# Ten node rows side by side in each partition, and the softmax division behind its transpose, in a two-layer graph network

**Profiler page.** One profiled execution on the slowest core, in us unless ns is written; L12 is line 12 of the kernel. 1 busy time (PEld: TensorE's weight loads), 2 busy tenths in 40 slices (PEclk: granted clock), 3 DMA queues, 4 the chain that ended last, 5 costly groups with the idle time before them and its releaser, 6 DMA issues. The chain is left out here.

```text
span 1735.0 us, 37007 instructions
## 1 busy us (share of the span) xinstructions
PE 1499.1 (86%) x12125; PEld 1381.3 (80%) x12126; DVE 1351.0 (78%) x3849; ACT 1008.3 (58%) x2472; POOL 981.2 (57%) x1020
## 2 busy tenths in 40 slices
PE   4776787759999999999999993799999999999996
PEld 3565666648888888888888883799999898998996
DVE  6878787729999999999999995466666666666663
ACT  4564667655565566556665540566666666666663
POOL 0110000047777777777777730777777777777773
PEclk9898999989999999999999996899999999999998
DMA  6776787664766767667666642666666666666662
GB/s 182 222 224 216 239 259 239 209 186 135 195 174 183 190 175 195 174 174 190 166 190 175 170 116 57 157 168 169 164 168 160 162 161 164 168 159 166 165 161 60
DMA packets 341529, 303.11 MB, mean 175 GB/s; under 512 B 103000, under 2 KB 306990, under 8 KB 336336
## 3 DMA queue, kind: packets, MB, share of 16 engines
q1 hardware_dynamic: 300439, 200.81, 42.2%
q0 software_dynamic: 40896, 99.90, 21.9%
HBM read 196.84 MB, written 103.72 MB: 173 GB/s over the span
## 5 line engine op out<-in xcount | busy, mean ns | idle before, releaser
L674 POOL DMA_INDIRECT sb_kv<-kv_rows,sb_src_all x500 | 496.0, 992 | 420.3 <-DMA kv_rows<-sb_kv 261.2
L701 POOL DMA_INDIRECT sb_kv<-x_rows,sb_src_all x500 | 473.2, 946 | 217.8 <-issue 144.8
L1450 ACT ACTIVATE sb_hn<-sb_xn 100x128 f32<-100x128 f32 x500 | 240.9, 482 | 263.6 <-DMA sb_kv<-x_rows,sb_src_all 152.7
L1163 DVE COPY sb_hT<-ps_b 128x400 f32<-128x400 f32 x250 | 143.0, 572 | 142.8 <-PE ps_b L1725 141.2
L1378 ACT ACTIVATE sb_hn<-sb_xn,sb_nstat 100x128 f32<-100x128 f32 x500 | 231.4, 495 | 15.2 <-DMA sb_xn<-in_x 15.2
L1453 ACT ACTIVATE sb_vw<-sb_kv 128x128 f32<-128x128 f32 x500 | 239.4, 479 | 0.0
L1525 PE MATMUL ps_b<-sb_w,sb_memberT 128*125 128x256 f32 x800 | 212.5, 407 | 9.8 <-DVE sb_kv L776 9.7
L1739 PE MATMUL ps_b<-sb_w,sb_hT 128*100 128x128 f32 x1000 | 195.5, 276 | 2.3
L1400 ACT COPY sb_memberT<-ps_b 100x512 f32<-100x512 f32 x150 | 75.8, 506 | 208.0 <-PE ps_b L1626 208.0
L1741 PE MATMUL ps_b<-sb_weaug,sb_memberT 66*100 66x128 f32 x1000 | 191.9, 272 | 0.0
L1740 PE MATMUL ps_b<-sb_w,sb_hT 128*100 128x128 f32 x1000 | 190.4, 272 | 0.0
(11 more groups left out here) (156 smaller groups left out, 3187.1 us busy)
## 6 DMA issues: line engine op xcount, KB each, us to landing
kv_rows<-sb_kv SPq DMA_DIRECT2D x40, 1120.0 KB
x_rows<-sb_xo SPq DMA_DIRECT2D x25, 1015.6 KB
sb_xn<-x_rows SPq DMA_DIRECT2D x250, 101.6 KB
sb_xn<-in_x SPq DMA_DIRECT2D x250, 100.0 KB
out_rows<-sb_xo SPq DMA_DIRECT2D x50, 500.0 KB
sb_kv<-in_edge_attr SPq DMA_DIRECT2D x500, 32.0 KB
sb_kv<-in_x SPq DMA_DIRECT2D x28, 560.0 KB
sb_kv<-kv_rows,sb_src_all POOLq DMA_INDIRECT x500
```

What stands on the lines that cost most here:

```text
L674: pool.indirect_dma_start(out=kvs[:, k % 4, t, :], out_offset=None, in_=kv_rows, in_offset=bass.IndirectOffsetOnAxis(ap=src_all[:, n:n + 1 ...
L701: pool.indirect_dma_start(out=xs1[:, k % 4, t, :], out_offset=None, in_=x1, in_offset=bass.IndirectOffsetOnAxis(ap=src_all[:, n:n + 1], ax ...
L1163: dve.tensor_copy(haT[:, n % 4, :, :, :], banks[n % 2][:, 0:4 * NODES].rearrange("c (t h n) -> c t h n", t=2, h=2)).then_inc(R.ha_sb, 1)
L1450: nc.scalar.activation(hn1[:, t, :], xn1[:, k % 4, t, 0:D], ACT.Relu, scale=xn1[:, k % 4, t, D:D + 1], bias=xn1[:, k % 4, t, D + 1:XW]).th ...
```

**Starting point.**

- median of 3 runs: 1737.46 us (1735.97 to 1740.61)
- profiled execution, and its span: 1736.76 us, 1735.0 us
- busy over the span: PE, DVE, ACT, POOL: 1499.1, 1351.0, 1008.3, 981.2 us
- busy from 500 to 800 us (attention): PE, DVE, ACT, POOL: 282.10, 292.41, 177.91, 227.91 us
- busy from 1120 to 1400 us (messages): PE, DVE, ACT, POOL: 265.05, 185.60, 177.02, 211.76 us
- granted TensorE clock, 500 to 800 and 1020 to 1080 us: 1.00 and 0.80
- DMA packets, and of them under 2 KB: 341529, 306990

**Reference program.**

```python
def attention(h, edge_index, ...):           # 4 heads of 32 channels
    q = (h @ Wq + bq).reshape(n, H, C)       # k and v alike
    src, dst = edge_index                    # 50000 edges, sorted by dst
    alpha = einsum('ehc,ehc->eh', q[dst], k[src]) / sqrt(C)
    ea = exp(alpha - segment_max(alpha, dst)[dst])
    alpha = ea / (segment_sum(ea, dst)[dst] + 1e-16)
    out = segment_sum(v[src] * alpha[:, :, None], dst)
    return out + (h @ Wskip + bskip)

def message(h, senders, receivers, edge_features, ...):
    h_self, h_send = split(h @ W_kernel + W_bias, 2)
    send = h_send[senders] + (edge_features @ We_kernel + We_bias)
    send = send * clip(in_degree[receivers], 1)
    return h_self + segment_sum(send, receivers)

h = relu(layernorm(x))                       # x: 50000 nodes x 128, f32
x = x + attention(h, (src, dst), ...)
h = relu(layernorm(x))
x = x + message(h, src, dst, edge_attr, ...)
```

**Modification.** The host lays the rows of x out by batch, partition and tile, so that the ten rows of a partition are one run of 5,120 bytes (5,200 in x1), and turns the output back. Loads and stores of node rows become one DMA each; sources are renumbered on VectorE in the table stage and written to a new edge list; the statistics of x are read back straight into place in place of being turned by TensorE. In the softmax, the exponentials `er` and sums `tot` (40 x 128) are turned by TensorE, and the addition, reciprocal and product then run on 128 x 40; the third piece of the scores moves ahead of them. The orders of TensorE's and ScalarE's steps stay.

```diff
             def stats_in(g):
                 sp.wait_ge(stat_out[g], 16)
-                sp.wait_ge(idx_all, 3)
...
+                    sp.dma_start(nstat[:, B * first:B * last, :].rearrange("p (b t) s -> p b (t s)", t=B),
+                                 stat_rows[GROUP * first:GROUP * last, :].rearrange("(b p t) s -> p b (t s)",
+                                                                                     p=NODES, t=B)
...
-            def nodes(k, j):
...
+            def nodes(k):
+                wait(sp, A.xo, 3 * (k - 4))
...
+                rows = x[GROUP * k:GROUP * (k + 1), :].rearrange("(p t) c -> p t c", t=B)
+                sp.dma_start(xn[:, k % 5, :, :], rows).then_inc(A.xn[k % 5], 16)
...
-                rows = x1[2 * B * NODES * m:2 * B * NODES * (m + 1), :].rearrange("(t n) c -> n t c", n=NODES)
+                rows = x1[2 * GROUP * m:2 * GROUP * (m + 1), :].rearrange("(s p t) c -> p s (t c)", s=2, t=B)
...
-                rows = out[B * NODES * k:B * NODES * (k + 1), :].rearrange("(t n) c -> n t c", n=NODES)
+                rows = out[GROUP * k:GROUP * (k + 1), :].rearrange("(p t) c -> p t c", t=B)
...
+            def renumber_sources():
+                dve.wait_ge(list_step, 3)
+                dve.tensor_copy(src_num, all_e[:, 0::2]).then_inc(renumber, 1)
...
+                elif n == 5:
+                    dve.wait_ge(A.wT, k + 1)
...
-                    ins = dve.tensor_scalar(tot_e[:], tot[:], 1e-16, None, ALU.add)
+                    ins = dve.tensor_scalar(tot_e[:], banks[5][:, WIN + BH:WIN + 2 * BH], 1e-16, None, ALU.add)
                 elif n == 6:
                     ins = dve.reciprocal(rtot[:], tot_e[:])
                 else:
-                    wait(dve, A.wT, k)
-                    ins = dve.tensor_tensor(wr[:], er[:], rtot[:], ALU.mult)
+                    ins = dve.tensor_tensor(wcol[:], banks[5][:, WIN:WIN + BH], rtot[:], ALU.mult)
...
                 stats(7)
+                if this:
+                    scores(k, 2)
+                stats(8)
                 if prev:
                     soft_step(k - 1, 5)
...
-                stats(10)
-                if this:
-                    scores(k, 2)
...
             def turn_alpha(k):
                 pe.wait_ge(A.alpha, k + 1)
-                wait(pe, A.vw, k)
+                wait(pe, A.soft, N_SOFT * (k - 1) + 3)
...
             def turn_weights(k):
-                pe.wait_ge(A.soft, N_SOFT * (k + 1))
-                nc.tensor.transpose(banks[5][:, 0:BH], wr[:], ident[0:BH, 0:BH]).then_inc(A.wT, 1)
+                pe.wait_ge(A.soft, N_SOFT * k + 5)
+                nc.tensor.transpose(banks[5][:, WIN:WIN + BH], er[:], ident[0:BH, 0:BH])
+                nc.tensor.transpose(banks[5][:, WIN + BH:WIN + 2 * BH], tot[:], ident[0:BH, 0:BH]).then_inc(A.wT, 1)
```

More of the change, by code:

```diff
@@ L22 @@
 BH = B * HEADS
+GROUP = B * NODES
+STAT_SPANS = ((0, 12), (12, 25), (25, 37), (37, BATCHES))
+HALF_UP = 12582912.0
 EPS = 1e-5
@@ L87, in build @@
     seg_rows = nc.dram_tensor("seg_rows", (TILES, SEG), F32, kind="Internal").ap()
+    edge_rows = nc.dram_tensor("edge_rows", (E, 2), I32, kind="Internal").ap()
     starts_dram = nc.dram_tensor("window_starts", (2 * TG, ROWS), I32, kind="Internal").ap()
@@ L146, in build @@
         tot = sb("tot", [BH, WIN])
-        tot_e = sb("tot_e", [BH, WIN])
-        rtot = sb("rtot", [BH, WIN])
-        wr = sb("wr", [BH, WIN])
+        tot_e = sb("tot_e", [128, BH])
+        rtot = sb("rtot", [128, BH])
+        wcol = sb("wcol", [128, BH])
         st = sb("st", [128, 2, 2 * B, 6])
@@ L158, in build @@
         nwt = sb("nwt", [128, 2, 2 * B])
-        nstat = sb("nstat", [NODES, 2, TILES])
+        nstat = sb("nstat", [NODES, TILES, 2])
         pstat = sb("pstat", [ROWS, PB * B, 2])
@@ L207, in build @@
         long_count = sb("long_count", [1, 1], I32)
+        tile_row = sb("tile_row", [1, TILES], I32)
         next_long = sb("next_long", [1, TILES], I32)
@@ L217, in build @@
         fresh = mem_raw[0:ROWS, 2100:2100 + TG * (WIN + 1)].rearrange("r (g e) -> r g e", g=TG)
-        stat_t = prod_raw[0:ROWS, 0:TG * 2 * NODES].rearrange("r (g n s) -> r g n s", g=TG, s=2)
+        src_num = vw_raw[0:ROWS, 0:EROWS]
+        src_part = vw_raw[0:ROWS, EROWS:2 * EROWS]
+        src_tile = vw_raw[0:ROWS, 2 * EROWS:3 * EROWS]
+        src_group = hn_raw[0:ROWS, 0:EROWS]
         def xp(b):
@@ L293, in build @@
         stat_in = [sem(f"stat_in{g}") for g in range(TG)]
-        stat_turned = sem("stat_turned")
-        stat_ready = sem("stat_ready")
+        renumber = sem("renumber")
+        edges_out = sem("edges_out")
         ones_set = sem("ones_set")
@@ L449, in stats_in, with edges_back @@
                 sp.wait_ge(stat_out[g], 16)
-                sp.wait_ge(idx_all, 3)
-                nodes = stat_rows[ROWS * NODES * g:ROWS * NODES * (g + 1), :]
-                sp.dma_start(stat_t[:, g, :, :], nodes.rearrange("(r n) s -> r n s", n=NODES)).then_inc(stat_in[g], 16)
+                first, last = STAT_SPANS[g]
+                with nc.allow_non_contiguous_dma(reason="80 bytes a run, once"):
+                    sp.dma_start(nstat[:, B * first:B * last, :].rearrange("p (b t) s -> p b (t s)", t=B),
+                                 stat_rows[GROUP * first:GROUP * last, :].rearrange("(b p t) s -> p b (t s)",
+                                                                                     p=NODES, t=B)
+                                 ).then_inc(stat_in[g], 16)
+            def edges_back():
+                sp.wait_ge(renumber, 10)
+                sp.dma_start(edge_rows.rearrange("(r c) two -> r (c two)", c=EROWS), all_e).then_inc(edges_out, 16)
             for b in range(2):
@@ L502, in _ @@
                 table_store(b)
+                if b == 4:
+                    edges_back()
                 if b == 10:
@@ L506, in _ @@
                     stats_out(b // 10 - 1)
-                if b == 21:
+                if b == 12:
                     stats_in(0)
@@ L510, in _ @@
                     stats_in(1)
-                if b == 31:
+                if b == 32:
                     stats_in(2)
@@ L517, in _ @@
             stats_in(3)
-            def nodes(k, j):
[L520 to L536, removed]
+            def nodes(k):
+                wait(sp, A.xo, 3 * (k - 4))
+                if k == 0:
+                    sp.wait_ge(list_step, 13)
+                rows = x[GROUP * k:GROUP * (k + 1), :].rearrange("(p t) c -> p t c", t=B)
+                sp.dma_start(xn[:, k % 5, :, :], rows).then_inc(A.xn[k % 5], 16)
             def segments(k):
@@ L546, in store @@
                 sp.wait_ge(A.stat, STAT_STEPS * (m + 1))
-                rows = x1[2 * B * NODES * m:2 * B * NODES * (m + 1), :].rearrange("(t n) c -> n t c", n=NODES)
+                rows = x1[2 * GROUP * m:2 * GROUP * (m + 1), :].rearrange("(s p t) c -> p s (t c)", s=2, t=B)
                 slots = slice(2 * (m % 2), 2 * (m % 2) + 2)
-                sp.dma_start(rows, xo[:, slots, :, :].rearrange("n s t c -> n (s t) c")).then_inc(A.stored[m % 2], 16)
+                sp.dma_start(rows, xo[:, slots, :, :].rearrange("n s t c -> n s (t c)")).then_inc(A.stored[m % 2], 16)
             def window_registers(k):
@@ L557, in _ @@
             for k in range(4):
-                for j in range(5):
-                    nodes(k, j)
+                nodes(k)
             for k in range(2):
@@ L564, in _, with tile_rows @@
                     first_windows = window_registers(0)
[L565 to L572, removed]
+                if k >= 1 and real(k + 1):
+                    segments(k + 1)
+                if k >= 3 and k % 2 == 1:
+                    store((k - 3) // 2)
+                if real(k + 4):
+                    nodes(k + 4)
+            def tile_rows(table, tile):
+                first = sp.value_load(tile_row[0:1, bass.ds(tile, 1)], min_val=0, max_val=N - GROUP + B - 1)
+                return table[bass.ds(first, NODES, step=B), :]
             def long_rows(S, table, width):
@@ L578, in before @@
                     sp.sem_inc(S.go, 1)
-                    sp.dma_start(lt_xn[:, 0:width], table[bass.ds(tile * NODES, NODES), :]).then_inc(S.rows, 16)
+                    sp.dma_start(lt_xn[:, 0:width], tile_rows(table, tile)).then_inc(S.rows, 16)
                 return before
@@ L586, in chunk @@
                     sp.sem_inc(S.go, 1)
-                    sp.dma_start(chunk_e[:], edges[bass.ds(c * ROWS, ROWS), :]).then_inc(S.edges, 16)
+                    sp.dma_start(chunk_e[:], edge_rows[bass.ds(c * ROWS, ROWS), :]).then_inc(S.edges, 16)
                     if S is S1:
@@ L595, in after @@
                     sp.sem_inc(S.go, 1)
-                    sp.dma_start(to[bass.ds(tile * NODES, NODES), :], lt_xo[:, 0:width]).then_inc(S.stored, 16)
+                    sp.dma_start(tile_rows(to, tile), lt_xo[:, 0:width]).then_inc(S.stored, 16)
                     sp.wait_ge(S.stored, i * 16)
```

(91 more changed lines are left out.)

**Predicted.** The prediction took a loop between TensorE's turn and VectorE's sums in attention to bound the step: 1737 + 29 (loop) - 8 (stores) = 1758 us, said as 1754 because some growth may hide; range 1726 to 1768 us.

**Effect.** Slower: a run takes 2.0% more time than it did.

The changed kernel takes 1776.03 us (median of 8 runs, 1769.96 to 1778.9); the kernel before, run beside it, 1740.4 us. The ratio is 1.0201, interval 1.0181 to 1.0222: slower by 35.6 us. The profiled execution took 1774.01 us, its span 1772.1 us.

The account below looks back on a forecast made before the run.

Parts of the forecast that it names:

- The loop: Attention: turn, weigh, head sums, members, sums, 8.6 us of TensorE; two steps grow by 1.2 us, about 29 us over 49.
- the rival reading: Attention: VectorE's total sets the step, 0.45 us a step less; with 8 us, about 1707 us; chance of faster 0.21.
- The row layout: Node rows: large descriptors gain only at exposed stores, some 8 us less together; prefetched node loads gain nothing.
- the two exposed stores: Last store before the first message gather at 1083.50 and last output store: some 8 us less together.
- the renumbering: Renumbering the sources: costs about 2 us, roughly balanced by the removed statistics turns.
- one cost the forecast put at nothing: Message stage: paced by GpSimd's gathers, 1.25 us apart; no cost of large rows was counted there.
- The last shading: Whole kernel: some of the loop's growth may hide, so the sum of 1758 us was lowered to 1754.
- the layout's term: The row layout's part of the sum: 8 us less, from the exposed stores.
- The message stage: After attention: paced by GpSimd's gathers, 1.25 us apart.

**Why the direction was right and the time wrong.**

**Main cause.** TensorE and VectorE close a loop in attention: TensorE turns the softmax weights, VectorE weighs the values by them, TensorE sums over the edges, VectorE adds those sums to the node rows, which frees the bank that TensorE needs on its way to the next turn. The change moved the division from beside this loop into it. Before, VectorE divided while TensorE still projected queries, and TensorE's turn found the weights nearly ready. After, VectorE has the denominators of the softmax early, waits 1.5 us a step until TensorE reaches the turn in its queue, and only then divides, 0.73 us less work but 0.97 us more between the turn and the weighing (1.26 us for 0.29). TensorE waits for what follows: from 500 to 800 us 21.0 us in 21 steps for the bank that VectorE frees, 12.3 us in 22 before. The step grew by 0.64 us, 31.5 us in 49 steps. With the softmax part alone the kernel took 1766.9 us beside 1740.8; with the row layout alone 1747.0; with all of the change, but the turn moved ahead of 1.1 us of TensorE's own work, 1729.4 for 1776.0.

**The loop, forecast as about 0.95 us more behind each turn, less a 0.70 us wait every second step, 29 us in all.** Right in mechanism and close in size: 0.97 us measured in one step and 0.92 us on average of all 50, 31.5 us over 49 steps in the changed kernel's trace, 28.9 in that of the softmax alone, 26.1 us by its medians. That the sum came so close is in part luck: the 0.70 us was the longest of eleven such waits from 500 to 800 us, which took 4.9 us together, 0.45 us each. With 0.45 us the same sum gives 35.5 us, so a few us of the growth did hide.

**VectorE's busy share as the sign of what sets the step** was the rival reading, by which the kernel would have ended at 1707 us. VectorE was busy 292.41 of 300 us before and 264.03 after, and the kernel is slower. Busy time taken off the fullest engine was worth nothing here, since it was put behind a handoff that this engine has to wait for.

**The row layout, forecast to give some 8 us by the two exposed stores, with the renumbering, put at 2 us, about balanced.** This is the step that failed: with the row layout alone the kernel took 1747.0 us beside 1740.8, 6.2 us more. The stores gave less. From the last store of x1 to the first message gather it was 12.2 us (1071.28 to 1083.50) with runs of 520 bytes and is 10.4 us (1106.86 to 1117.23) with runs of 5,200. These are SyncE's lines of the last two stores, before and changed (start, duration; their ends are the times above):

```profile
1046.80 24.48 SPq L549 DMA_DIRECT2D x_rows<-sb_xo  x2
...
1086.87 19.99 SPq L554 DMA_DIRECT2D x_rows<-sb_xo  x2
```

From the last sums to the end it is 14.2 us before (1720.80 to 1735.0) and 14.0 after (1758.09 to 1772.1). So large runs gave 2 us, not 8. The Trainium skill, DMA: Bandwidth & Descriptors, in Specifications, puts the smallest transfer for full rate at 512 bytes; the rows of before, at 512 and 520 bytes, were already there, and the small gain agrees with that.

The renumbering costs more: 4.2 us where it stands, not 2. From the second to the third store of keys and values in the table stage 14.07 us pass (43.65 to 57.72) for 9.86 before (41.16 to 51.02); it is 14.06 us with the row layout alone and 9.86 with the softmax alone. How much of that is left at the end of the table stage is open: with the softmax alone, whose table stage is unchanged, the first turn also came at 401.6 us for 395.8, so the executions differ there by as much.

And one cost the forecast put at nothing. With the large rows ScalarE waits longer in the message stage for gathered rows to land, from 1400 to 1690 us 4.4 us on average for 2.4 (before, then changed; us in total, times, longest):

```profile
ACT sb_hn L1450 <- DMA sb_kv<-x_rows,sb_src_all: 54.3, 23, 3.8
...
ACT sb_hn L1467 <- DMA sb_kv<-x_rows,sb_src_all: 91.4, 21, 6.1
```

With the softmax alone it is 45.8 us in 23 waits, with the row layout alone 46.9 us in 16. The gathers leave at the same pace, but from the last of them to the end it is 3 us more in each of the three kernels with the new layout (29.9 to 31.1 us for 27.1 in both with the old). That the late gathers cause these 3 us was not shown. So of the 14 us between 8 us less, as forecast, and 6.2 us more, as measured, the stores account for 6 and the end for 3; the rest is not settled.

**The last shading.** The terms summed to 1758 us, and 4 us were taken off because some of the growth might hide. In the changed kernel's trace the loop grew by 31.5 us, more than the 29 of the sum. Forecast was 16.5 us over the 1737.5 known then, measured 35.6: about 14 us of the difference are the layout's term (+6.2 for -8), 4 the shading. The two halves of the change, measured alone, make 26.1 + 6.2 = 32.3 of the 35.6 us; the 3.3 us left are within the intervals of the three.

**The message stage** was forecast not to move, being paced by GpSimd's gathers, 1.25 us apart. It didn't: 499 intervals took 624.4 us before and 624.8 after.

**What to carry to other kernels.**

Before moving work across a handoff, close the loop: from the fixed place of one engine's instruction in its queue, through what the other engine must then do, back to what frees the first. Work that is cheaper behind the handoff can still cost more there, if ahead of it it ran beside the other engine's work; here the trace showed it as a new wait of the very engine that was relieved. When such a change is made, the place of the handoff in the other engine's queue may have to move with it: here that alone was worth 46.7 us.

**What the runs showed that was not expected.**

With the turn ahead, GpSimd no longer waits for weighed values at all: its 500 gathers in attention run from 367.6 to 1024.7 us, and 499 of its idle gaps are issue gaps of 0.30 us. That is 1.317 us a gather for 1.25 in the message stage, 13.2 us for ten, next to the step of 13.26 us: a second limit lies right behind the loop. Once the stage has filled (from 440 us on) VectorE isn't seen to wait for a gather, so the two are close, and which is the limit was not tried.

With the large rows TensorE's clock falls now and then in the message stage. From 1130 to 1690 us TensorE's longest wait for ScalarE is 1.6 us before and 3.3 us in the changed kernel. Within 0.6 us of the end of four of these waits, of 2.0 to 3.3 us, the granted clock of the changed kernel falls from 1.00 to 0.50 (1.2 for 2.4 GHz) for a short stretch; of the 25 us windows from 1145 to 1695 us four hold 0.93, where before and with the softmax alone every one holds 1.00.

The reciprocal went from 945 ns for 128 numbers a partition (on 40 partitions) to 403 ns for 40 (on 128), about 6.2 ns for each number, while the addition beside it went from 301 to 199 ns (with its input now in PSUM), 1.2 ns for each. The Trainium skill, VectorE: DVE Perf Modes, says in First, the fixed hardware budget, that the reciprocal is a hardware divide by iteration; the fivefold slope agrees with that.
